# Causal attention in a transformer block: work divided anew between score units, value products, PSUM banks and the mask's engine

## The chip, the core and the metric

The kernel runs on one core of one Trainium2 chip. The metric is the device time of one execution in microseconds (us). Three executions of the kernel before took 1255.05, 1256.25 and 1257.87 us; the median is 1256.25 us.

## What is computed

The reference is one block with adaptive layer norm: compressed attention with 16 heads over 2048 tokens of width 256, then a gated layer whose weights are integers with scales. Cut to what the change touches:

```python
scores = jnp.einsum('bhqd,bhkd->bhqk', query, key) * scale
causal = jnp.tril(jnp.ones((S, S), dtype=jnp.bool_))
scores = jnp.where(causal[None, None, :, :], scores, -1000000000.0)
attn = jax.nn.softmax(scores, axis=-1)
out = jnp.einsum('bhqk,bhkd->bhqd', attn, value)
```

## The kernel before

Three blocks run one behind the other: `prepare` (norms, keys, the common value matrix), `attend` (the 16 heads) and `last_layers`. The change is in `attend`.

The 2048 queries are 16 tiles of 128. Tile i needs the keys up to its own, so its scores are i+1 blocks of 128 keys. They are cut into **units** of up to 512 keys, which fill one PSUM bank: 1 unit for tiles 0 to 3, 2 for tiles 4 to 7, 3 for tiles 8 to 11, 4 for tiles 12 to 15, `NU` = 40 units in a head. The last unit of a tile holds its diagonal block. A unit passes through these steps:

- `score` (TensorE, L793, L794, L797): three matmuls (a split into high and low parts) into one of five banks `scores0` to `scores4`, unit v into bank v mod 5. It waits for the exponentials of unit v-5 (`exp_done`). On a diagonal block a bf16 matmul of the identity with the mask is added (L796).
- `maximum` (VectorE, L861; L859 where a tile is one unit; L864 joins the units of a tile).
- `exponentials` (ScalarE, L937), which need the maximum of the whole tile, into `prob`.
- turning (TensorE, L825): one 128x128 transpose for each block, into a bank `work`.
- moving the turned unit to SBUF, `pt`: even units by ScalarE (`move_even`, L953), odd ones by VectorE (`move_odd`, L873).

Four query tiles are a group (a "chunk"). Once all its units are moved, `values` (L813) multiplies its turned probabilities with `vals`, whose 64 columns fill half of the array; the matmuls of successive key blocks go to the two halves of the array and of the bank. ScalarE takes the lower half out (`low_rows`, L945) and VectorE adds it to the upper one (`take_outputs`, L881). `pt` has two buffers, so that the first two moves into one wait for the value product two groups earlier (`pv_done`). Each head also projects the next head's queries in four parts (`QP_AFTER`, L779 to L781; GpSimd rotates and splits them), and GpSimd scales the outputs (L1003).

The order is written out by hand. `step(h, v)` of each engine turns or moves unit v, and tables say how far ahead the others are: `LEAD_S`, `LEAD_M` and `LEAD_E` for scores, maxima and exponentials, `QP_AFTER` and `PV_BEFORE` for projections and value products. Numbers of 40 and more belong to the next head. The three banks `work0` to `work2` go round in one order of use (`bank_order`) over turned units, projections and value products; each use waits until the third one before it has been taken out.

Of the kernel before, what the change touches and what calls it, by code (L numbers as in the profile page):

```python
# [9 lines left out]
BF16 = mybir.dt.bfloat16  # L10
# [5 lines left out]
P = 128  # L16
# [25 lines left out]
LEAD_S = {1: [6], 2: [7, 6], 3: [5, 5, 5], 4: [7, 6, 6, 7]}  # L42
LEAD_M = {1: [5], 2: [6, 6], 3: [5, 6, 5], 4: [7, 6, 6, 6]}
LEAD_E = {1: [3], 2: [4, 3], 3: [2, 3, 3], 4: [3, 4, 3, 4]}
MAXIMA_LAST = {3: [1, 2], 4: [1]}
# [6 lines left out]
QP_AFTER = {9: 0, 17: 1, 26: 2, 38: 3}  # L52
DVE_CHUNKS = 2
PV_BEFORE = {7: 0, 23: 1, 34: 2, 42: 3}


def width(v):

    i = TILE_OF[v % NU]
    return min(CH, (i + 1) * P - (v % NU - FIRST[i]) * CH)  # L60


def chunk_of(v):

    return TILE_OF[v % NU] // TPC + NC * (v // NU)

# [34 lines left out]
def bank_order():  # L101

    uses = [("q", c - NC) for c in range(NC)]
    for v in range(START + NU):
        if v >= START and v in PV_BEFORE:
            uses.append(("o", PV_BEFORE[v]))
# [7 lines left out]
BANK = {use: n % WBANKS for n, use in enumerate(USES)}  # L114
BEFORE = {use: USES[n - WBANKS] for n, use in enumerate(USES) if n >= WBANKS}
assert (NU + 2 * NC) % WBANKS == 0
assert all(USES[-k] == ("t", START + NU - k) for k in range(1, WBANKS + 1))


def adaln_block(nc, x, w_cq, q_scale, w_qn, w_qr, w_ckv, kv_scale, w_kn, w_v, w_kr, w_o,  # L120
# [5 lines left out]
    with ExitStack() as whole:  # L126
# [8 lines left out]
        identb = alloc(whole, "identb", [P, P], BF16)  # L135
        maskb = alloc(whole, "maskb", [P, P], BF16)
# [40 lines left out]
def prepare(nc, g, alloc):  # L177
# [4 lines left out]
    ident, identb, maskb, mod, eps, kvs = (g[k] for k in ("ident", "identb", "maskb", "mod", "eps", "kvs"))  # L182
# [4 lines left out]
    with ExitStack() as ctx:  # L187
# [45 lines left out]
        mk32 = sb("mk32", [P, P])  # L233
# [23 lines left out]
        consts_ready = sem("consts_ready")  # L257
# [48 lines left out]
        def _(sp):  # L306
            sp.dma_start(ident[:, :], ident_in).then_inc(s_small, 16)
            sp.dma_start(mk32[:, :], mask_in).then_inc(s_small, 16)
# [49 lines left out]
        def _(dve):  # L358
# [9 lines left out]
            did(dve.tensor_copy(identb[:, :], ident[:, :]))  # L368
            did(dve.tensor_copy(maskb[:, :], mk32[:, :]), consts_ready)
# [286 lines left out]
def attend(nc, g, alloc):  # L656
# [4 lines left out]
    ident, identb, maskb = g["ident"], g["identb"], g["maskb"]  # L661
# [3 lines left out]
    with ExitStack() as ctx:  # L665
# [18 lines left out]
        pt = [sb(f"pt{b}", [P, n, CH]) for b, n in ((0, 12), (1, 16))]  # L684
# [13 lines left out]
        scored = sem("scored")  # L698
        unit_max = sem("unit_max")
# [15 lines left out]
        def transposed(v):  # L715

            i, n = TILE_OF[v % NU], width(v) // P
            j0, r = (v % NU - FIRST[i]) * TPC, i % TPC
            return pt[(i // TPC) % 2][:, j0:j0 + n, r * P:(r + 1) * P]
# [5 lines left out]
        parked = pt[0][:, TPC:12, :]  # L725
# [21 lines left out]
        def outputs(c):  # L747
            return wbank[BANK[("o", c)]]
# [14 lines left out]
        def _(pe):  # L763
            def bank_free(h, use, last=False):

                kind, n = BEFORE[use]
                if last and (kind == "q" or kind == "t" and n >= NU):
                    return
                if kind == "t":
                    wait_moved(pe, h, n)  # L770
                elif kind == "q":
                    pe.wait_ge(q_taken, after(h, NC, NC + n + 1))
                else:
                    pe.wait_ge(o_taken, after(h, NC, 1 + n + 1))
# [8 lines left out]
            def score(h, v):  # L783
# [7 lines left out]
                b, k0 = sbank[u % SBANKS], (u - FIRST[i]) * CH  # L791
# [7 lines left out]
            def values(h, c, at_end=False):  # L799

                last = FIRST[TPC * c + 3] + UNITS[TPC * c + 3] - 1
                kind, n = BEFORE[("o", c)]
                if kind == "t" and not (at_end and n >= NU):
                    last = max(last, n)
                else:
                    bank_free(h, ("o", c), at_end)
                wait_moved(pe, h, last - 1)
                wait_moved(pe, h, last)
                full = TPC * c
                for j in range(full + TPC):  # L810
# [4 lines left out]
                ins.then_inc(pv_done, 1)  # L815

            def step(h, v, last=False):
                if v >= START and v in PV_BEFORE:
                    values(h, PV_BEFORE[v], last)
# [17 lines left out]
            for c in range(NC):  # L837
                if c >= WBANKS:
                    pe.wait_ge(q_taken, c - WBANKS + 1)
                project(wbank[c % WBANKS], c, wq_hi[:, 0, :], wq_lo[:, 0, :])  # L840
# [11 lines left out]
        def _(dve):  # L852
            def maximum(h, v):
# [13 lines left out]
            def move_odd(h, v):  # L867
# [3 lines left out]
                if starts_chunk(v) or starts_chunk(v - 1):  # L871
                    dve.wait_ge(pv_done, after(h, NC, chunk_of(v) + 1))
                dve.tensor_copy(transposed(v), turned_bank(v)).then_inc(odd_moved, 1)  # L873

            def take_outputs(h, c):
                dve.wait_ge(on_ready, after(h, NC, c + 1))
                dve.wait_ge(tmp_ready, after(h, NC, c + 1))
                q0 = low_from(c)
                if q0:
                    dve.tensor_copy(oraw[:, c * CH:c * CH + q0], outputs(c)[0:KVR, 0:q0])  # L880
                dve.tensor_tensor(oraw[:, c * CH + q0:(c + 1) * CH], outputs(c)[0:KVR, q0:CH], tmp[:, q0:CH],  # L881
                                  ALU.add).then_inc(o_taken, 1)

            def step(h, v, last=False):
# [19 lines left out]
                if v >= START and v in PV_BEFORE:  # L904
                    take_outputs(h, PV_BEFORE[v])
# [18 lines left out]
            for c in range(NC - 2, NC):  # L924
                cols = slice(c * CH, (c + 1) * CH)
                dve.wait_ge(o_taken, NC * (NH - 1) + 1 + c + 1)
# [3 lines left out]
        def _(act):  # L930
# [9 lines left out]
            def low_rows(h, c):  # L940

                act.wait_ge(pv_done, after(h, NC, 2 + c + 1))
                act.wait_ge(o_taken, after(h, NC, 1 + c))
                q0 = low_from(c)
                act.activation(tmp[:, q0:CH], outputs(c)[KVR:P, q0:CH], ACT.Copy).then_inc(tmp_ready, 1)  # L945

            def move_even(h, v):
# [3 lines left out]
                if starts_chunk(v) or starts_chunk(v - 1):  # L951
                    act.wait_ge(pv_done, after(h, NC, chunk_of(v) + 1))
                act.activation(transposed(v), turned_bank(v), ACT.Copy).then_inc(even_moved, 1)  # L953

            def step(h, v, last=False):
# [7 lines left out]
                if v >= START and v in PV_BEFORE:  # L963
                    low_rows(h, PV_BEFORE[v])
# [3 lines left out]
            for c in range(NC):  # L968
                act.wait_ge(qp_done, c + 1)
                act.activation(first_y[c][:, :], wbank[c % WBANKS][:, :], ACT.Copy).then_inc(q_taken, 1)  # L970
# [11 lines left out]
        def _(pool):  # L982
# [15 lines left out]
            def norm_outputs(h, chunks):  # L998
                pool.wait_ge(rb_loaded, after(h, 16, 16))
                for c in chunks:  # L1000
                    cols = slice(c * CH, (c + 1) * CH)
                    pool.wait_ge(o_taken, after(h, NC, 1 + c + 1))
# [474 lines left out]
```

## Time and profile before

| | |
|---|---|
| median of three executions | 1256.25 us |
| the profiled execution | 1256.34 us |
| its span, first to last instruction | 1254.6 us |
| mean granted TensorE clock | 0.974 of full |
| busy in the span: TensorE matmul, VectorE, ScalarE, GpSimd | 94%, 62%, 58%, 47% |

Busy shares are means over three blocks with different limits. A start and a length in the timeline are us from the span's start; matmuls overlap, so that the distance between two starts, not a length, tells what one costs.

### The profile page before, as it was taken

Reading aid. Unit: us, or ns where it says so; the run is one execution under the profiler, and the core shown is the slowest. Engines: PE = TensorE matmul, PEld = TensorE weight load, DVE = VectorE, ACT = ScalarE, POOL = GpSimd, SP = SyncE. Lnnn points to the kernel's source line nnn. Section 1 sums busy time; section 2 is a strip of 40 time slices with the busy share of each in tenths; the row PEclk is TensorE's granted clock in tenths of the full one; section 3 lists DMA queues with packets and bytes.
Section 4 is the critical chain, followed back from the end, with each engine's and each line's share of the span. In section 5 each row is a group of like instructions: output and inputs, shape, how many; then the busy total and the mean of one; then the engine's idle time right before and its main releaser. Section 6 shows DMA issues by size and latency. Waiting matters only on the chain. (4 is left out here: it accounts for less than half of the span.)

```text
span 1254.6 us, 22182 instructions
## 1 busy us (share of the span) xinstructions
PE 1180.7 (94%) x6874; PEld 867.9 (69%) x6874; DVE 775.0 (62%) x1671; ACT 730.0 (58%) x1888; POOL 589.2 (47%) x511
## 2 busy tenths in 40 slices
PE   5859999999999999999999999999999999599997
PEld 5737676767676767676767676767777776387886
DVE  3887565657575757575757575656566565466664
ACT  2637575757575757575757575756666666254221
POOL 2537474656565565655656474746565540100000
PEclk8879999999999999999999999999999999799999
DMA  9220010000000000000010101010101010550000
GB/s 264 68 70 1 2 33 15 19 17 17 17 17 17 17 17 17 17 17 21 13 30 4 34 0 34 0 34 0 34 0 34 0 34 1 179 191 1 18 17 33
DMA packets 23161, 42.36 MB, mean 34 GB/s; under 512 B 5920, under 2 KB 15776, under 8 KB 20704
## 3 DMA queue, kind: packets, MB, share of 16 engines
q1 hardware_dynamic: 22496, 39.16, 11.7%
q0 software_dynamic: 640, 2.88, 0.8%
q8 instruction: 14, 0.23, 0.1%
q14 instruction: 11, 0.09, 0.0%
HBM read 31.42 MB, written 10.62 MB: 34 GB/s over the span
## 5 line engine op out<-in xcount | busy, mean ns | idle before, releaser
L861 DVE TENSOR_REDUCE mx<-scores 128x1 f32<-128x512 f32 (+2 forms) x576 | 350.2, 619 | 161.6 <-PE scores L797 155.0
L937 ACT ACTIVATE prob<-scores,nm 128x512 f32<-128x512 f32 (+3 forms) x640 | 395.6, 626 | 88.2 <-DVE nm L864 78.1
L825 PE MATMUL work<-ident,prob 128*128 128x128 f32 x2176 | 327.4, 276 | 11.9 <-ACT prob L937 6.9
L825 PEld LDWEIGHTS work<-ident,prob 128*128 128x128 f32 x2176 | 258.5, 141 | 73.4 <-issue 19.2
L953 ACT ACTIVATE pt<-work 128x512 f32<-128x512 f32 (+2 forms) x320 | 179.3, 560 | 202.6 <-PE work L825 200.7
L793 PE MATMUL scores<-k_hi,q_hi 128*128 128x512 f32 (+3 forms) x640 | 273.5, 427 | 9.4 <-DVE q_lo L745 6.4
L797 PE MATMUL scores<-k_hi,q_lo 128*128 128x512 f32 (+3 forms) x640 | 253.3, 396 | 0.0
L813 PE MATMUL work<-pt,vals 128*64 128x512 f32 (+3 forms) x1280 | 247.8, 533 | 0.9 <-DVE pt L873 0.9
L733 POOL TENSOR_TENSOR yc<-y,cosr 64x512 f32<-64x512 f32 x60 | 77.0, 1283 | 336.7 <-ACT y L962 336.7
L794 PE MATMUL scores<-k_lo,q_hi 128*128 128x512 f32 (+3 forms) x640 | 233.8, 365 | 0.0
L813 PEld LDWEIGHTS work<-pt,vals 128*64 128x64 f32 x1280 | 100.9, 136 | 143.6 <-issue 130.7
L873 DVE COPY pt<-work 128x512 f32<-128x512 f32 (+3 forms) x320 | 184.2, 576 | 16.8 <-PE work L825 16.3
L793 PEld LDWEIGHTS scores<-k_hi,q_hi 128*128 128x128 f32 x640 | 121.8, 190 | 25.2 <-DVE q_lo L745 7.6
L797 PEld LDWEIGHTS scores<-k_hi,q_lo 128*128 128x128 f32 x640 | 124.1, 194 | 16.4
L937 ACT ACTIVATION_READ_ACCUMULATOR prob<-scores,nm 128x1 f32 x640 | 132.5, 207 | 0.0
L794 PEld LDWEIGHTS scores<-k_lo,q_hi 128*128 128x128 f32 x640 | 122.9, 192 | 3.7
L881 DVE TENSOR_TENSOR oraw<-work,tmp 64x384 f32<-64x384 f32 (+1 forms) x64 | 41.3, 645 | 116.3 <-ACT tmp L945 116.3
L1003 POOL TENSOR_TENSOR sinr<-oraw,cosr 64x512 f32<-64x512 f32 x62 | 78.7, 1298 | 70.6 <-DMA cosr<-rl_scratch 70.6
L745 POOL TENSOR_TENSOR q_lo<-y,q_hi 128x512 fp32r<-128x512 f32 x60 | 76.8, 1279 | 4.7
L735 POOL TENSOR_TENSOR ys<-y,sinr 32x512 f32<-32x512 f32 x60 | 76.6, 1277 | 4.7
L741 POOL TENSOR_TENSOR q_hi<-y,zeros 128x512 fp32r<-128x512 f32 x60 | 76.6, 1276 | 4.7
L737 POOL TENSOR_TENSOR ys<-y,sinr 32x512 f32<-32x512 f32 x60 | 76.5, 1275 | 4.7
(202 smaller groups left out, 1257.0 us busy)
## 6 DMA issues: line engine op xcount, KB each, us to landing
cosr<-rl_scratch SPq DMA_DIRECT2D x16, 512.0 KB, 4.7
ot_scratch<-sinr SPq DMA_DIRECT2D x16, 512.0 KB, 4.2
ot<-ot_scratch SPq DMA_DIRECT2D x16, 512.0 KB, 8.8
xs<-in_L_attn_x_dram SPq DMA_DIRECT2D x4, 512.0 KB, 14.7
xn<-in_L_attn_W_o_dram SPq DMA_DIRECT2D x1, 2048.0 KB, 8.3
x<-in_L_attn_x_dram SPq DMA_DIRECT2D x1, 2048.0 KB, 13.0
out_dram<-res SPq DMA_DIRECT2D x4, 512.0 KB, 2.9
z<-in_L_attn_W_dq_nope_dram POOLq DMA_DIRECT2D x1, 1024.0 KB, 7.2
```

The source lines that it names most:

```text
L733: eng.tensor_tensor(yc[rot, :], y[rot, :], cosr[rot, cols], ALU.mult).then_inc(chain, 1)
L745: eng.tensor_tensor(q_lo[:, cols], y[:, :], q_hi[:, cols].bitcast(F32), ALU.subtract).then_inc(q_ready, 1)
L793: pe.matmul(b[:, 0:n], q_hi[:, q], k_hi[:, k], start=True, stop=False)
L794: pe.matmul(b[:, 0:n], q_hi[:, q], k_lo[:, k], start=False, stop=False)
L797: pe.matmul(b[:, 0:n], q_lo[:, q], k_hi[:, k], start=False, stop=True).then_inc(scored, 1)
L813: ins = pe.matmul(outputs(c)[half * KVR:(half + 1) * KVR, q0:CH], vals[:, j, :], pt[c % 2][:, j, q0:CH], start=(j < 2), stop=(j >= full + 2))
L825: ins = pe.transpose(wbank[BANK[("t", v)]][:, k * P:(k + 1) * P], prob[:, v % SBANKS, k * P:(k + 1) * P], ident[:, :])
L861: dve.tensor_reduce(mx[:, i, k:k + 1], b, AX_X, ALU.max).then_inc(unit_max, 1)
L873: dve.tensor_copy(transposed(v), turned_bank(v)).then_inc(odd_moved, 1)
L937: act.activation(prob[:, v % SBANKS, 0:n], sbank[v % SBANKS][:, 0:n], ACT.Exp, bias=nm[:, i:i + 1], accum_out=lsum[:, i, k:k + 1]).then_in ...
L953: act.activation(transposed(v), turned_bank(v), ACT.Copy).then_inc(even_moved, 1)
L1003: pool.tensor_tensor(on[:, cols], oraw[:, cols], rb[:, cols], ALU.mult).then_inc(on_ready, 1)
```

## The change

- `UNITS` stays, but the blocks of a tile are spread evenly (`blocks_of`): tile 4 is 384+256 keys and no longer 512+128, tile 8 is 384+384+384 and no longer 512+512+128.
- The mask is added on VectorE, on the 128 columns of the diagonal block in its score bank, ahead of that unit's maximum and with a wait between the two (`masked`). The bf16 matmul and its two bf16 tables are gone.
- `work0` and `work1` are for turned units alone and alternate; `work2` is for value products and projections.
- Groups are a table (four of four tiles). The third group's value product runs in two pieces, before units 26 and 30 are turned; the fourth's before unit 45, which is unit 5 of the next head. `LOW_AT` and `TAKE_AT` give ScalarE's and VectorE's places by themselves.
- In `values` the half of the array is `j % 2` for each key block j, where the last two blocks of a group were the other way round.
- The leads, `MAXIMA_LAST` and the projections' places have other numbers.

```diff
-LEAD_S = {1: [6], 2: [7, 6], 3: [5, 5, 5], 4: [7, 6, 6, 7]}
...
+LEAD_S = {1: [6], 2: [7, 3], 3: [6, 6, 6], 4: [6, 6, 6, 7]}
...
-QP_AFTER = {9: 0, 17: 1, 26: 2, 38: 3}
+QP_AFTER = {11: 0, 21: 1, 32: 2, 40: 3}
...
-PV_BEFORE = {7: 0, 23: 1, 34: 2, 42: 3}
+PV_BEFORE = {9: (0, 0, 4), 17: (1, 0, 8), 26: (2, 0, 6), 30: (2, 6, 12), 45: (3, 0, 16)}
+LOW_AT = {9: 0, 17: 1, 30: 2, 45: 3}
+TAKE_AT = {9: 0, 18: 1, 30: 2, 45: 3}
...
+    each, more = divmod(i + 1, UNITS[i])
+    return [each + (k < more) for k in range(UNITS[i])]
...
-BANK = {use: n % WBANKS for n, use in enumerate(USES)}
...
+BANK = {use: n % (WBANKS - 1) for n, use in enumerate(TURNED)} | {use: WBANKS - 1 for use in OTHERS}
...
-                if u == FIRST[i] + UNITS[i] - 1:
-                    pe.matmul(b[:, n - P:n], identb[:, :], maskb[:, :], start=False, stop=False)
...
-                    half = j % 2 if j < full + 2 else (j + 1) % 2
-                    ins = pe.matmul(outputs(c)[half * KVR:(half + 1) * KVR, q0:CH], vals[:, j, :],
-                                    pt[c % 2][:, j, q0:CH], start=(j < 2), stop=(j >= full + 2))
...
+                    ins = pe.matmul(outputs(n)[j % 2 * KVR:(j % 2 + 1) * KVR, q0:tiles * P], vals[:, j, :],
+                                    probs(n)[:, j, q0:tiles * P], start=(j < 2), stop=(j >= full + tiles - 2))
...
+                if k == UNITS[i] - 1:
+                    dve.tensor_tensor(b[:, n - P:n], b[:, n - P:n], mask[:, :], ALU.add).then_inc(masked, 1)
+                    dve.wait_ge(masked, after(h, NT, i + 1 + NT * (v // NU)))
```

**Place 1, TensorE at the end of a head.** Before, from the last matmul of unit 39's scores (bank `scores4`) to the first of the next head's unit 0 (`scores0`):

```order
L797 MATMUL scores4<-k_hi,q_lo 128x512
L752 REGISTER_ALU
L825 MATMUL work0<-ident,prob 128x128 x4
L813 MATMUL work1<-pt0,vals 64x512 x9
L813 MATMUL work1<-pt0,vals 64x384
L813 MATMUL work1<-pt0,vals 64x256
L813 MATMUL work1<-pt0,vals 64x128
L752 REGISTER_ALU
L825 MATMUL work2<-ident,prob 128x128 x4
L790 REGISTER_ALU
L793 MATMUL scores0<-k_hi,q_hi 128x128
```

Now, from the same matmul to unit 1 of the next head (`scores1`):

```order
L854 MATMUL scores4<-k_hi,q_lo 128x512
L804 REGISTER_ALU
L879 MATMUL work0<-ident,prob 128x128 x4
L849 REGISTER_ALU
L852 MATMUL scores0<-k_hi,q_hi 128x128
L853 MATMUL scores0<-k_lo,q_hi 128x128
L854 MATMUL scores0<-k_hi,q_lo 128x128
L879 MATMUL work1<-ident,prob 128x128 x3
L849 REGISTER_ALU
L852 MATMUL scores1<-k_hi,q_hi 128x256
L853 MATMUL scores1<-k_lo,q_hi 128x256
L854 MATMUL scores1<-k_hi,q_lo 128x256
```

The third group's value product (`pt0`) stood behind unit 39's scores and now stands earlier; two turned units and one small score unit are all that is left between unit 39's scores and those of the next head's unit 1.

**Place 2, TensorE around the fourth group's value product.** Before, with unit 2 of the next head's scores (`scores2`) ahead of it and the turning of unit 2 behind it:

```order
L790 REGISTER_ALU
L793 MATMUL scores2<-k_hi,q_hi 128x256
L794 MATMUL scores2<-k_lo,q_hi 128x256
L796 MATMUL scores2<-maskb,identb 128x128
L797 MATMUL scores2<-k_hi,q_lo 128x256
L813 MATMUL work2<-pt1,vals 64x512 x13
L813 MATMUL work2<-pt1,vals 64x384
L813 MATMUL work2<-pt1,vals 64x256
L813 MATMUL work2<-pt1,vals 64x128
L752 REGISTER_ALU
L825 MATMUL work0<-ident,prob 128x128 x3
```

Now, with unit 11's scores (`scores1`) ahead of it and the turning of unit 5 behind it:

```order
L854 MATMUL scores0<-k_hi,q_lo 128x512
L849 REGISTER_ALU
L852 MATMUL scores1<-k_hi,q_hi 128x512
L853 MATMUL scores1<-k_lo,q_hi 128x512
L854 MATMUL scores1<-k_hi,q_lo 128x512
L831 REGISTER_ALU
L866 MATMUL work2<-pt1,vals 64x512 x13
L866 MATMUL work2<-pt1,vals 64x384
L866 MATMUL work2<-pt1,vals 64x256
L866 MATMUL work2<-pt1,vals 64x128
L879 MATMUL work1<-ident,prob 128x128 x2
```

The product itself is the same in columns; it stands three units later.

**Place 3, ScalarE around the same product** (`tmp` is what it takes out of it, `pt` the moved units). Before:

```order
L937 ACTIVATE prob,lsum<-scores3,nm 128x512 [waits max_ready]
L950 REGISTER_ALU
L953 ACTIVATE pt0<-work0 128x128 [waits pv_done,turned]
L936 REGISTER_ALU
L937 ACTIVATE prob,lsum<-scores4,nm 128x512 [waits max_ready]
L950 REGISTER_ALU
L953 ACTIVATE pt0<-work0 128x3x128 [waits turned]
L945 ACTIVATE tmp<-work2 64x512 [waits o_taken,pv_done]
L937 ACTIVATE prob,lsum<-scores0,nm 128x128
```

Now:

```order
L1006 REGISTER_ALU
L1009 ACTIVATE pt1<-work0 128x3x128 [waits pv_done,turned]
L992 REGISTER_ALU
L993 ACTIVATE prob,lsum<-scores3,nm 128x512 [waits max_ready]
L1001 ACTIVATE tmp<-work2 64x512 [waits o_taken,pv_done]
```

The move of unit 4, the first into `pt1` for the next head, waits for `pv_done` of this product, and it now stands ahead of the product's own copy to `tmp`, with the exponentials of unit 8 between them.

**VectorE at unit 39, now:** the mask stands between the score and its maximum.

```order
L910 REGISTER_ALU
L912 TENSOR_TENSOR scores4<-scores4,mask 128x128 [waits scored]
L913 REGISTER_ALU
L917 TENSOR_REDUCE mx<-scores4 128x1 [waits masked]
L919 REGISTER_ALU
L920 TENSOR_REDUCE nm<-mx 128x1 [waits unit_max]
L944 TENSOR_REDUCE l<-lsum 128x12 [waits exp_done]
L910 REGISTER_ALU
L912 TENSOR_TENSOR scores0<-scores0,mask 128x128 [waits scored]
L913 REGISTER_ALU
L915 TENSOR_REDUCE nm<-scores0 128x1 [waits masked]
```

## Rows read from the trace of the kernel before

**Rows 1.** The page: busy us of each engine, share of the span, instructions.

```profile
PE 1180.7 (94%) x6874; PEld 867.9 (69%) x6874; DVE 775.0 (62%) x1671; ACT 730.0 (58%) x1888; POOL 589.2 (47%) x511
```

**Rows 2.** One head: start:end and length, busy us by engine, granted TensorE clock, DMA.

```profile
475.00:536.25 61.25, 60.41 (x367) 43.14 (x365) 37.85 (x82) 39.75 (x110) 36.13 (x30) 1.00 0.08 19
```

**Rows 3.** TensorE timeline: start us, length us, then the idle time before and its releaser.

```profile
467.63 0.63 PE L825 MATMUL work<-ident,prob 128*128 128x128 f32 x4 [0.29 <-DVE oraw L881]
...
528.90 0.63 PE L825 MATMUL work<-ident,prob 128*128 128x128 f32 x4 [0.29 <-DVE oraw L881]
...
500.55 0.44 PE L793 MATMUL scores<-k_hi,q_hi 128*128 128x384 f32 x1 [0.20 <-ACT prob L937]
```

**Rows 4.** TensorE timeline: a masked unit and an unmasked one, 512 columns.

```profile
469.03 0.39 PE L794 MATMUL scores<-k_lo,q_hi 128*128 128x512 f32 x1
...
469.62 0.71 PE L825 MATMUL work<-ident,prob 128*128 128x128 f32 x5
...
470.40 0.40 PE L794 MATMUL scores<-k_lo,q_hi 128*128 128x512 f32 x1
...
470.86 0.40 PE L793 MATMUL scores<-k_hi,q_hi 128*128 128x512 f32 x1
```

**Rows 5.** TensorE timeline: masked units of 128, 256 and 384 columns, then a wait.

```profile
511.63 0.27 PE L794 MATMUL scores<-k_lo,q_hi 128*128 128x128 f32 x1
511.74 0.23 PE L796 MATMUL scores<-maskb,identb 128*128 128x128 bf16 x1
...
511.93 0.52 PE L825 MATMUL work<-ident,prob 128*128 128x128 f32 x3
...
512.40 0.28 PE L794 MATMUL scores<-k_lo,q_hi 128*128 128x256 f32 x1
512.52 0.23 PE L796 MATMUL scores<-maskb,identb 128*128 128x128 bf16 x1
...
512.94 0.34 PE L794 MATMUL scores<-k_lo,q_hi 128*128 128x384 f32 x1
513.12 0.23 PE L796 MATMUL scores<-maskb,identb 128*128 128x128 bf16 x1
...
513.92 0.63 PE L825 MATMUL work<-ident,prob 128*128 128x128 f32 x4 [0.34 <-ACT prob L937]
```

**Rows 6.** TensorE timeline: the value products of groups 0, 2 and 3.

```profile
471.65 1.30 PE L813 MATMUL work<-pt,vals 128*64 128x512 f32 x8
...
506.41 4.73 PE L813 MATMUL work<-pt,vals 128*64 128x512 f32 x24
...
519.89 6.45 PE L813 MATMUL work<-pt,vals 128*64 128x512 f32 x32
```

**Rows 7.** Groups by line and shape: busy us, mean ns of one, idle before.

```profile
L861 DVE TENSOR_REDUCE mx<-scores 128x1 f32<-128x512 f32 x432 | 293.0, 687 | 131.3 <-PE scores L797 124.8 <-issue 0.3
...
L953 ACT ACTIVATE pt<-work 128x384 f32<-128x384 f32 x32 | 16.1, 503 | 98.5 <-PE work L825 98.5
...
L861 DVE TENSOR_REDUCE mx<-scores 128x1 f32<-128x128 f32 x48 | 13.5, 281 | 12.0 <-PE scores L797 12.0
```

**Rows 8.** Timelines: last score of tile 14, its maxima, first exponential, next score.

```profile
562.32 0.42 PE L797 MATMUL scores<-k_hi,q_lo 128*128 128x384 f32 x1
...
562.77 0.56 DVE L861 TENSOR_REDUCE mx<-scores 128x1 f32<-128x384 f32 x1 [0.77 <-PE scores L797]
563.37 0.16 DVE L864 TENSOR_REDUCE nm<-mx 128x1 f32<-128x4 f32 x1
...
563.56 0.69 ACT L937 ACTIVATE prob<-scores,nm 128x512 f32<-128x512 f32 x1 [0.85 <-DVE nm L864]
...
564.39 0.50 PE L793 MATMUL scores<-k_hi,q_hi 128*128 128x512 f32 x1
```

**Rows 9.** Timelines: ScalarE behind a value product, VectorE's three maxima in a row.

```profile
473.08 0.49 ACT L945 ACTIVATE tmp<-work 64x384 f32<-64x384 f32 x1 [0.89 <-PE work L813]
...
556.84 1.60 DVE L861 TENSOR_REDUCE mx<-scores 128x1 f32<-128x512 f32 x3
```

More of the change, by code:

```diff
@@ L134, in adaln_block @@
         ident = alloc(whole, "ident", [P, P], F32)
-        identb = alloc(whole, "identb", [P, P], BF16)
-        maskb = alloc(whole, "maskb", [P, P], BF16)
+        mask = alloc(whole, "mask", [P, P], F32)
         mod = alloc(whole, "mod", [P, 12], F32)
@@ L683, in attend @@
         prob = sb("prob", [P, SBANKS, CH])
-        pt = [sb(f"pt{b}", [P, n, CH]) for b, n in ((0, 12), (1, 16))]
+        pt = [sb(f"pt{b}", [P, PT_COLS[b]]) for b in range(2)]
+        parked = pt[0][:, TPC * CH:(TPC + NC + 1) * CH].rearrange("p (k n) -> p k n", n=CH)
         mx = sb("mx", [P, NT, 4])
@@ L698, in attend @@
         scored = sem("scored")
+        masked = sem("masked")
         unit_max = sem("unit_max")
@@ L764, in bank_free @@
             def bank_free(h, use, last=False):
+                if use not in BEFORE:
+                    return
                 kind, n = BEFORE[use]
-                if last and (kind == "q" or kind == "t" and n >= NU):
+                if last and kind == "t" and n >= NU:
+                    return
+                if last and kind == "q":
+                    earlier = [m for k, m in OTHERS[:OTHERS.index(use)] if k == "o"]
+                    if earlier:
+                        pe.wait_ge(o_taken, after(h, NG, 1 + earlier[-1] + 1))
                     return
@@ L773, in bank_free @@
                 else:
[L774 removed]
+                    pe.wait_ge(o_taken, after(h, NG, 1 + n + 1))
             def project(b, c, wh_hi=wh_hi, wh_lo=wh_lo):
@@ L794, in score, with values @@
                 pe.matmul(b[:, 0:n], q_hi[:, q], k_lo[:, k], start=False, stop=False)
-                if u == FIRST[i] + UNITS[i] - 1:
-                    pe.matmul(b[:, n - P:n], identb[:, :], maskb[:, :], start=False, stop=False)
                 pe.matmul(b[:, 0:n], q_lo[:, q], k_hi[:, k], start=False, stop=True).then_inc(scored, 1)
[L799 to L810, printed above, removed]
+            def values(h, n, j0, j1, at_end):
+                full, tiles = GROUPS[n]
+                if j0 == 0:
+                    last = group_units(n)[1]
+                    bank_free(h, ("o", n), at_end)
+                    wait_moved(pe, h, last - 1)
+                    wait_moved(pe, h, last)
+                for j in range(j0, j1):
                     q0 = max(0, j - full) * P
-                    half = j % 2 if j < full + 2 else (j + 1) % 2
-                    ins = pe.matmul(outputs(c)[half * KVR:(half + 1) * KVR, q0:CH], vals[:, j, :],
-                                    pt[c % 2][:, j, q0:CH], start=(j < 2), stop=(j >= full + 2))
-                ins.then_inc(pv_done, 1)
+                    ins = pe.matmul(outputs(n)[j % 2 * KVR:(j % 2 + 1) * KVR, q0:tiles * P], vals[:, j, :],
+                                    probs(n)[:, j, q0:tiles * P], start=(j < 2), stop=(j >= full + tiles - 2))
+                if j1 == full + tiles:
+                    ins.then_inc(pv_done, 1)
             def step(h, v, last=False):
                 if v >= START and v in PV_BEFORE:
-                    values(h, PV_BEFORE[v], last)
+                    values(h, *PV_BEFORE[v], last)
                 if last and v >= NU:
```

121 lines of the change are left out of this document (71 added, 50 removed).

## Prediction

> **What bounds the kernel now.** The page comes first. TensorE is busy for 94% of the span and no other engine for more than 62% [rows 1]. But a mean over three blocks is no limit, so I took one head out of the loop. It lasts 61.25 us: the same wait, with the same 0.29 us, stands at 467.63 and at 528.90 [rows 3]. In it TensorE is busy for 60.41 us at the full granted clock, VectorE for 37.85, ScalarE for 39.75, GpSimd for 36.13 [rows 2]. So TensorE's own stream of instructions sets the head, and the 0.84 us that are left are its waits. A wait costs more than its idle time, as the pipe refills: from the mask matmul at 513.12 to the turning at 513.92 are 0.80 us, where a masked last pass of 384 columns takes 0.18 + 0.13 = 0.31 (both worked out below), so 0.34 us of idle time cost 0.49 [rows 5]. With 0.15 for each of some five waits, the waits cost 0.84 + 0.75 = 1.6 us a head and the stream without them is 59.65 us. Two of the waits are for the bank of a value product (0.44 at 528.90 and, though the row names ScalarE, 0.49 at 513.92, where the turned unit takes the bank that the third group's product had) [rows 3, 5]; the rest is for exponentials, as at 500.55 [rows 3].
>
> The Trainium skill (Trainium Kernel Development and Optimization, Performance Expectations) says that matmul busy time is a bad measure of distance to the limit and that the busy share of weight loads is a good one. Weight loads are busy for 43.14 of the 61.25 us, 70% [rows 2], which by that rule would leave room on TensorE; the starts in [rows 4] follow each other with no hole, so I count by starts.
>
> **The change, part by part, in us a head.** Everything up to "new waits" is TensorE's stream, counted from start to start.
>
> *Mask off TensorE.* From the second pass of a masked unit to the next instruction behind it are 469.62 - 469.03 = 0.59; of an unmasked one 470.86 - 470.40 = 0.46 [rows 4]. The mask costs 0.13, though its matmul starts only some 0.04 ahead of the next: behind so short a matmul the next weights are not yet in. For a unit of 128 columns it is 0.30 (511.63 to 511.93) against two passes of 0.11, so 0.08 [rows 5]. Sixteen diagonal units, four of them of 128 columns: 12 x 0.13 + 4 x 0.08 = **-1.85**.
>
> *Equal units.* A pass costs 0.23 for 512 columns, 0.18 for 384 (512.94 to 513.12), 0.12 for 256 (512.40 to 512.52), and 0.11 for 128 (511.63 to 511.74), no less than for 256 [rows 4, 5]. Of one pass, 512+128 to 384+256 saves 0.04 to 0.05 (tile 4), 512+512+128 to three of 384 saves 0.03 to 0.04 (tiles 8 and 12), 512+256 to 384+384 costs 0.01 (tiles 5, 9, 13). In all some 0.1 a pass, three passes: **-0.3**. VectorE and ScalarE handle the same columns in as many instructions.
>
> *Halves of the array.* The products of groups 2 and 3 differ by four full key blocks and 6.45 - 4.73 = 1.72 [rows 6]: two blocks, one in each half, take 0.86, so a half needs 0.86 for 512 columns and 0.215 for 128. The last four blocks have 512, 384, 256 and 128 columns. Before, the halves got 512+128 and 384+256, both 640: 1.07, and the product of group 0, which is only this, takes 1.30 with its ends [rows 6]. Now they get 512+256 = 768 and 384+128 = 512, and the fuller half ends 0.21 later. Nothing hides that: the next instruction needs the whole array. Four groups: **+0.85**.
>
> *The product in two pieces.* Each entry and exit of a product costs what group 0's shows over its columns, 1.30 - 1.07 = 0.23 [rows 6]: **+0.25**.
>
> *Waits that go.* With a bank of their own, products and turned units no longer wait for each other, and the tables move the rest: all of the **-1.6** is taken off here, and what comes is counted afresh.
>
> *VectorE.* The mask add is not in the trace. The nearest row is the maximum over 128 columns, 281 ns [rows 7]. The bounds are that, and twice that if writing back to the bank costs as much again. I take 0.29. Sixteen of them are 4.6 us, 37.85 to 42.5 of 61: still no bound over a head. But each lies in a chain.
>
> *New waits, place 1: the end of a head.* The chain from a tile's last score to its first exponential and the score that needs the bank is in [rows 8]: the maximum starts 0.03 after the matmul's end (562.32 + 0.42 to 562.77), the joining 0.05 after, the exponential 0.03 after the joining's end (563.53 to 563.56), and the next score 0.14 after the exponential (564.25 to 564.39). Put 0 where unit 33 is turned. The scores of unit 39 take 0.70, and their last matmul's end, 0.40 after its start at 0.46, is 0.86. Mask 0.90 to 1.19, maximum (687 ns [rows 7]) 1.22 to 1.91, joined at 2.10, exponentials of unit 36 2.13 to 2.82, so unit 41's scores can start at 2.96. TensorE has before them only unit 39 (0.70), unit 34 (turned in 0.44), unit 40 (0.35), unit 35 (0.44): 1.93. It waits **1.0**. Behind it stand unit 42's scores, which need the next exponentials (0.69 more, 3.64; TensorE is there at 3.31): **0.3**. ScalarE moves unit 34 only after both and unit 36 after two more, which holds unit 38's turning, now with two banks, by **0.15**. Before, the third group's product stood in this very place and covered the chain; now it stands earlier, at 26 and 30, where it covers the like chains of tiles 13 and 14.
>
> *Place 2: behind the fourth group's product.* ScalarE's move of unit 4 waits for that product's end, since it writes the buffer that the product reads, and lies ahead of everything else on ScalarE. ScalarE starts 0.2 after TensorE has gone on (473.08 against 472.9, where the row at 471.65 ends less 0.07) [rows 6, 9] and the move of 384 columns takes 503 ns [rows 7]: free at 0.7, with 0.14 for the signal 0.84. TensorE turns unit 5 in 0.27 and then needs that bank for unit 6: **0.55**.
>
> *Place 3: tile 12.* VectorE comes out of the second product with maxima of units 23 to 27, two moves, a mask and a copy in one row; in such a row one of 512 columns takes 0.60, as three take 1.60 with the last one's end [rows 9]. The exponentials of unit 24 then end some 0.4 after TensorE wants its bank for unit 29: **0.4**.
>
> Places that I walked through and found covered: unit 13's move, the projections, the products' own bank, GpSimd (36 of 61 busy, its work the same), SyncE (nothing moved but with the value products). For what I did not see, **0.25**. New waits: 1.45 + 0.55 + 0.4 + 0.25 = **+2.65**.
>
> Sum: -1.85 - 0.3 + 0.85 + 0.25 - 1.6 + 2.65 = **0.0** us a head. The loop has 15. In the last head there is no next one, so place 1's and 2's waits are not new; it gains about 1.5. Against them I put as much for the bounds all lying upward (mask add, moves that come late). The sum is made against the profiled execution's 1256.34 us (span 1254.6), 0.1 above the median, so it predicts **1256 us**: what the mask and the bank give back goes into the uneven halves and into chains that lost their cover.
>
> **The rivals.** Within 0.2% (2.5 us) a measurement can't tell from no change.
>
> *A, balance, as above:* 45%. 1256, own range 1246 to 1267, since new waits between 2.0 and 3.3 us a head move it by -10 to +10.
>
> *B, slower: two banks for turned units.* A unit's bank must be moved out before the second unit behind it is turned, where it was the third. A row with a move late by one VectorE operation of 0.6, which three banks forgave, then stops TensorE. If that comes twice a head, the price is 1.2 x 15 = 18 us: 1274. It decides from where new waits exceed 2.65 + 0.2. For it: 4.6 us more on VectorE and ScalarE's three exponentials in a row. Against it: the moves now stand ahead of the maxima. 27%.
>
> *C, faster: the chains are covered.* If places 2 and 3 and the unseen part don't come and place 1 costs its 1.45, a head is 1.2 shorter: 1238. For it: the busy shares leave VectorE and ScalarE a third of a head. 23%.
>
> *D, TensorE's stream is not the bound.* Then taking 1.05 us net off it brings nothing, and only the difference of the waits, 2.65 - 1.6, counts: +16, 1272. This is where the skill's rule on weight loads would lead. Against it: starts without holes [rows 4]. 5%.
>
> **Numbers.** Faster: 13 of A's 45 points and C's 23: 0.36. Same: 18 of A's and 1 of the rest: 0.19. Slower: 0.45. The range 1239 to 1277 leaves out the half of C below 1238 and the tail of B.
>
> **What would show it.** The head's period stays within 0.7 of 61.25. TensorE's busy time falls by about 1 us a head, no L796 is left. Group 0's product grows from 1.30 to 1.51. Idle time before the scores (released by the exponentials) grows to 15 us and more over the span, and stands behind unit 40; ScalarE waits some 6 us in L1009 ahead of a move. Idle time released by `oraw` is gone. The mask add takes 0.27 to 0.33. Wrong would be: a clock that falls below 1.00 in the loop, an add of 0.5, or idle time at turned units (L879) above 1 us a head, which is B.

## The result, and the profile after

The changed kernel takes 1266.0 us (median of four executions, 1265.15 to 1266.81) against 1256.2 for the one before: the ratio is 1.0077, 95% interval 1.0059 to 1.0094. It is slower by 10 us; the prediction was 1256, "no change". The time lies inside the range (1239 to 1277) and in the own range of rival A, but the sum came out at no change where there was a loss.

The page of the changed kernel: busy us, share of the span and instructions of each engine, the granted clock in 40 slices, and the group of the mask add (busy us, mean ns of one, idle time before and its releaser).

```profile
PE 1176.8 (93%) x6618; PEld 863.5 (68%) x6618; DVE 854.0 (68%) x1925; ACT 725.5 (57%) x1888; POOL 588.4 (47%) x511
...
PEclk8779999999999999999999999999999999699999
...
L912 DVE TENSOR_TENSOR scores<-scores,mask 128x128 f32<-128x128 f32 x256 | 74.3, 290 | 9.8 <-PE scores L854 5.7
```

TensorE issues 256 matmuls fewer (the masks) and its granted clock is 1.00 of full in a head of the loop, as before. The add takes 290 ns, as taken. VectorE grew by 79 us against [rows 1], 74.3 of them the add, and is still not the fullest engine.

One head of the changed kernel, in the columns of [rows 2]:

```profile
475.00:536.81 61.81, 60.10 (x350) 42.73 (x349) 42.87 (x98) 39.43 (x109) 36.11 (x30) 1.00 0.08 17
```

TensorE is busy 0.31 us less and the head is 0.56 longer. From the first turning of unit 10 in the first head to the same in the last one are 918.3 us before and 927.1 after, 15 heads of 61.22 and of 61.81. So the loop brings +8.9 us. From there to the last value product's start are 41.7 and 43.3 us, +1.6. The start of the loop is 0.3 later and what follows the last product 0.7 shorter. Together +10.0, the difference of the spans (1254.6 and 1264.6).

All the waits of TensorE over 0.1 us in that head (its timeline; start, length, then idle time and releaser):

```profile
498.02 0.50 PE L852 MATMUL scores<-k_hi,q_hi 128*128 128x512 f32 x1 [0.32 <-ACT prob L993]
...
517.40 0.39 PE L852 MATMUL scores<-k_hi,q_hi 128*128 128x256 f32 x1 [1.05 <-ACT prob L993]
...
535.37 0.55 PE L879 MATMUL work<-ident,prob 128*128 128x128 f32 x3 [0.29 <-ACT pt L1009]
```

These are the three places of the prediction: tile 12 (place 3), unit 41's scores at the end of the head (place 1), unit 6 behind the fourth product (place 2). The two waits of [rows 3] and the one of [rows 5] are gone.

Place 1 as a chain, from the timelines of TensorE, VectorE and ScalarE of the same kernel:

```profile
514.89 0.39 PE L854 MATMUL scores<-k_hi,q_lo 128*128 128x512 f32 x1
...
515.84 0.51 PE L879 MATMUL work<-ident,prob 128*128 128x128 f32 x3
```

```profile
515.32 0.30 DVE L912 TENSOR_TENSOR scores<-scores,mask 128x128 f32<-128x128 f32 x1
515.65 0.69 DVE L917 TENSOR_REDUCE mx<-scores 128x1 f32<-128x512 f32 x1
516.38 0.16 DVE L920 TENSOR_REDUCE nm<-mx 128x1 f32<-128x4 f32 x1
```

```profile
516.57 0.69 ACT L993 ACTIVATE prob<-scores,nm 128x512 f32<-128x512 f32 x1 [1.79 <-DVE nm L920]
517.15 0.19 ACT L993 ACTIVATION_READ_ACCUMULATOR prob<-scores,nm 128x1 f32 x1
```

Unit 39's last score ends at 515.28. Mask, maximum, join and one exponential take 1.98 us, and TensorE starts unit 41 at 517.40, when its own work has been done since 516.35. The Trainium skill (Perfetto Trace Analysis, Optimization Strategy) reads a gap that repeats, on the engine that should be saturated, as a possible sign that memory for the next tile is short. The trace agrees: what is missing is a free score bank, and the gap is 1.05 us in every head.

Place 2 on ScalarE, and the product on TensorE that ends in front of it:

```profile
528.05 6.65 PE L866 MATMUL work<-pt,vals 128*64 128x512 f32 x32
534.64 0.44 PE L879 MATMUL work<-ident,prob 128*128 128x128 f32 x2
```

```profile
534.82 0.49 ACT L1009 ACTIVATE pt<-work 128x384 f32<-128x384 f32 x1 [7.52 <-PE work L866]
```

ScalarE stands for 7.5 us, longer than the whole product (6.65), and this costs TensorE only the 0.29 at its end.

The products of groups 0 and 1, where [rows 6] has 1.30 for group 0:

```profile
539.29 1.50 PE L866 MATMUL work<-pt,vals 128*64 128x512 f32 x8
...
548.91 3.22 PE L866 MATMUL work<-pt,vals 128*64 128x512 f32 x16
```

Each whole product is 0.20 to 0.22 longer, the third one's two pieces together too.

**How waits are counted below.** For each TensorE instruction I took the distance from the start of the one before, less the shortest usual distance (5th percentile) for the same three shapes in a row. The excess, summed over a head without the smallest pieces (some 0.02 us and less), holds the idle time and what a wait costs besides ("the refill"). It is 1.62 us a head before and 3.19 after. So the stream itself went from 59.60 to 58.62. A wait that comes in every head at a row of shapes found nowhere else in that kernel escapes this count. With the shortest distances taken over all kernels of this document, and pieces under 0.05 left out, the waits go from 1.5 to 3.2 and the distances without any excess fall by 1.1 and not 1.0: the count holds to about a tenth.

### The profile page after: what moved, and what is told of

It reads as the page before. It is cut to its first block and busy times, and to the rows that moved or that the text cites. A ratio compares the mean times of both kernels' runs of the same rounds, so it can differ in the third digit from the quotient of the medians.

```text
span 1264.6 us, 22211 instructions
## 1 busy us (share of the span) xinstructions
PE 1176.8 (93%) x6618; PEld 863.5 (68%) x6618; DVE 854.0 (68%) x1925; ACT 725.5 (57%) x1888; POOL 588.4 (47%) x511
## 5 line engine op out<-in xcount | busy, mean ns | idle before, releaser
L917 DVE TENSOR_REDUCE mx<-scores 128x1 f32<-128x512 f32 (+1 forms) x576 | 348.2, 619 | 102.9 <-PE scores L854 92.6
L879 PE MATMUL work<-ident,prob 128*128 128x128 f32 x2176 | 340.5, 277 | 8.1 <-ACT pt L1009 7.0
L879 PEld LDWEIGHTS work<-ident,prob 128*128 128x128 f32 x2176 | 262.5, 141 | 100.7 <-issue 35.8
L852 PE MATMUL scores<-k_hi,q_hi 128*128 128x512 f32 (+3 forms) x640 | 278.3, 435 | 30.3 <-ACT prob L993 21.7
L929 DVE COPY pt<-work 128x384 f32<-128x384 f32 (+2 forms) x320 | 193.3, 604 | 161.8 <-PE work L879 161.8
L1009 ACT ACTIVATE pt<-work 128x512 f32<-128x512 f32 (+2 forms) x320 | 171.3, 535 | 200.0 <-PE work L866 112.8
L866 PE MATMUL work<-pt,vals 128*64 128x512 f32 (+3 forms) x1280 | 264.6, 535 | 0.9 <-DVE pt L929 0.9
L854 PE MATMUL scores<-k_hi,q_lo 128*128 128x512 f32 (+3 forms) x640 | 233.1, 364 | 0.0
L854 PEld LDWEIGHTS scores<-k_hi,q_lo 128*128 128x128 f32 x640 | 121.1, 189 | 13.6
L912 DVE TENSOR_TENSOR scores<-scores,mask 128x128 f32<-128x128 f32 x256 | 74.3, 290 | 9.8 <-PE scores L854 5.7
```

The costliest lines, as they stand in the source:

```text
L852: pe.matmul(b[:, 0:n], q_hi[:, q], k_hi[:, k], start=True, stop=False)
L866: ins = pe.matmul(outputs(n)[j % 2 * KVR:(j % 2 + 1) * KVR, q0:tiles * P], vals[:, j, :], probs(n)[:, j, q0:tiles * P], start=(j < 2), sto ...
L879: ins = pe.transpose(wbank[BANK[("t", v)]][:, k * P:(k + 1) * P], prob[:, v % SBANKS, k * P:(k + 1) * P], ident[:, :])
L917: dve.tensor_reduce(mx[:, i, k:k + 1], b, AX_X, ALU.max).then_inc(unit_max, 1)
```

## The experiments

Times are medians, with the ratio to the kernel before, run on the same chip, and its 95% interval.

**1. Equal halves in the changed kernel.**

```diff
+                    half = j % 2 if j < full + 2 else (j + 1) % 2
-                    ins = pe.matmul(outputs(n)[j % 2 * KVR:(j % 2 + 1) * KVR, q0:tiles * P], vals[:, j, :],
+                    ins = pe.matmul(outputs(n)[half * KVR:(half + 1) * KVR, q0:tiles * P], vals[:, j, :],
```

> The changed kernel with the last two key blocks of each value product back on the other halves of the array (512+128 and 384+256 columns). Ledger theory: 0.21 us less for each of 64 products, 13.3 us off the changed kernel's 1266.0: 1252.7 us, a ratio of 0.997 to the kernel before; group 0's product shrinks by 0.21, all waits stay. Rival, the shorter products only lay bare chains of maxima and exponentials: over 1260 us, with longer idle times ahead of scores.

Measured: 1253.35 us, 0.9975 [0.9965, 0.9985]. This one line turns the loss into a small gain over the kernel before. The head is 61.00 us, 0.81 shorter. Group 0's product is back at its old length and place 1 waits as before:

```profile
472.60 1.30 PE L867 MATMUL work<-pt,vals 128*64 128x512 f32 x8
...
511.87 0.39 PE L852 MATMUL scores<-k_hi,q_hi 128*128 128x256 f32 x1 [1.05 <-ACT prob L994]
```

**2. Uneven halves in the kernel before** (its line `half = ...` becomes `half = j % 2`).

```diff
-                    half = j % 2 if j < full + 2 else (j + 1) % 2
+                    half = j % 2
```

> The kernel before with nothing changed but the halves: each block j goes to half j mod 2. Ledger theory: 64 products each 0.21 us longer, nothing hides it: 1256.2 + 13.3 = 1269.5 us, ratio 1.0106. Rival, the longer product lets ScalarE and VectorE catch up and saves waits elsewhere (1.6 us a head are waits): 1260 to 1264.

Measured: 1268.32 us, 1.0102 [1.0085, 1.0119], a head of 62.07, with the waits unchanged (1.56 a head). Undone in one kernel and done in the other, the halves are worth 12 to 13 us, 0.8 a head. TensorE's stream sets the head in both kernels, or this would not have come out whole: rival D falls.

**3. Only the mask on VectorE, in the kernel before.**

```diff
-                if u == FIRST[i] + UNITS[i] - 1:
-                    pe.matmul(b[:, n - P:n], identb[:, :], maskb[:, :], start=False, stop=False)
...
+                if k == UNITS[i] - 1:
+                    dve.tensor_tensor(b[:, n - P:n], b[:, n - P:n], mask[:, :], ALU.add).then_inc(masked, 1)
+                    dve.wait_ge(masked, after(h, NT, i + 1 + NT * (v // NU)))
```

> The kernel before with nothing changed but the mask, which is added on VectorE. Ledger theory: 1.85 us a head off TensorE, and 0.32 us more in each tile's chain; the trace of before shows scores of units 33 to 38 starting 0.14 to 0.29 us after the exponentials they wait for, so two or three tiles give back about 0.4 us each: 1256.2 - 16 x 0.6 = about 1247 us. Rival, the mask on VectorE is what made the change slower: 1260 us and more.

Measured: 1256.68 us, 1.0003 [0.9993, 1.0013]. A miss of 10 us: I had expected something to be left of the gain, and nothing was; it isn't the 1260 and more of the rival either. The stream lost its 1.85 us a head and the waits rose from 1.6 to some 3.5. The largest are behind the last tile and at the banks of the products:

```profile
515.38 0.63 PE L819 MATMUL work<-ident,prob 128*128 128x128 f32 x4 [0.67 <-ACT prob L934]
...
530.36 0.63 PE L819 MATMUL work<-ident,prob 128*128 128x128 f32 x4 [0.43 <-DVE oraw L878]
```

**4. The mask back on TensorE, in the changed kernel** (the edit of 3 in reverse).

```diff
+                if u == FIRST[i] + UNITS[i] - 1:
+                    pe.matmul(b[:, n - P:n], identb[:, :], maskb[:, :], start=False, stop=False)
```

> The changed kernel with the mask back on TensorE as a bf16 matmul. Ledger theory: 1.85 us a head more on TensorE; place 1's wait 0.45 shorter and place 3's about 0.3, so 1266 + 16 x 1.1 = 1284 us. Rival, VectorE's longer chain is the cause of the loss: 1256 to 1266 us.

Measured: 1280.97 us, 1.0198 [1.0181, 1.0215], a head of 62.85. The stream gets its 1.85 back and the waits fall by 0.9, since the add leaves place 1's chain:

```profile
524.54 0.39 PE L856 MATMUL scores<-k_hi,q_hi 128*128 128x256 f32 x1 [0.64 <-ACT prob L996]
```

So in the new arrangement of order, banks and units the move of the mask is worth 15 us, and in the old one nothing. Which of the three makes the difference, no run separates.

**5. Units of 512 and a rest, in the changed kernel.**

```diff
-    each, more = divmod(i + 1, UNITS[i])
-    return [each + (k < more) for k in range(UNITS[i])]
+    return [min(TPC, i + 1 - TPC * k) for k in range(UNITS[i])]
```

> The changed kernel with the units cut as before (512 keys and a rest). Ledger theory: 0.3 us a head more on TensorE and nothing else: 1266.0 + 4.8 = 1271 us. Rival, equal units matter for the tables' fit, as a first unit of 512 keys delays each chain: 1276 us and more.

Measured: 1272.48 us, 1.0133 [1.0116, 1.0150]: 6.5 us over the changed kernel, 0.48 a head, where the ledger had 0.3 for the passes. Of it 0.08 is waits, net: unit 4, now 512 columns, holds up place 2 for longer, and other waits are shorter:

```profile
537.67 0.65 PE L878 MATMUL work<-ident,prob 128*128 128x128 f32 x4 [0.51 <-ACT pt L1008]
```

**6. The banks apart from the rest:** the old tables, units, mask, halves and whole products, but `work2` for products and projections and two banks for turned units.

```diff
-BANK = {use: n % WBANKS for n, use in enumerate(USES)}
+BANK = {use: n % (WBANKS - 1) for n, use in enumerate(TURNED)} | {use: WBANKS - 1 for use in OTHERS}
```

> The kernel before (its units, its tables, mask on TensorE, balanced halves, whole products before units 7, 23, 34 and 42) with one part of the change: products and projections in a bank of their own and two banks for turned units. Ledger theory: 0.93 us a head of waits for a product's bank go, but the trace of before shows four units a head whose move ends 0.15 to 0.70 us after the second unit behind has begun to be turned; these now wait, about 2.3 us with the signal: 1256 + 16 x 1.3 = 1277 us. Rival, the own bank alone is a gain: 1241 us.

Measured: 1277.55 us, 1.0167 [1.0150, 1.0184]. With the old order, two banks for turned units cost 21 us. TensorE now waits for VectorE's moves:

```profile
467.78 0.41 PE L885 MATMUL work<-ident,prob 128*128 128x128 f32 x2 [0.41 <-DVE pt L932]
...
488.75 0.63 PE L885 MATMUL work<-ident,prob 128*128 128x128 f32 x4 [0.67 <-DVE pt L932]
...
493.49 0.41 PE L885 MATMUL work<-ident,prob 128*128 128x128 f32 x2 [0.40 <-DVE pt L932]
```

That is rival B's mechanism, and it is real. In the changed kernel it hardly shows. Its tables put the moves ahead of the maxima, which is the likely reason; no run changes the tables alone.

**7. Equal halves, and the fourth product before unit 44.** It aims at place 2: the product then stands ahead of unit 4's turning, so that the move of unit 4 finds it ended.

```diff
-PV_BEFORE = {9: (0, 0, 4), 17: (1, 0, 8), 26: (2, 0, 6), 30: (2, 6, 12), 45: (3, 0, 16)}
+PV_BEFORE = {9: (0, 0, 4), 17: (1, 0, 8), 26: (2, 0, 6), 30: (2, 6, 12), 44: (3, 0, 16)}
```

(`LOW_AT` and `TAKE_AT` likewise.)

> The changed kernel with balanced halves, and the fourth group's product before unit 44 is turned, no longer 45, so that ScalarE's move of unit 4 is not queued ahead of the product it waits for. Place theory: place 2's wait (0.29 idle, 0.6 with the refills) goes and nothing comes: 1253.35 - 15 x 0.6 = 1244 us. Rival, the wait moves on to the next exponentials, since ScalarE now copies the product ahead of unit 8's: 1251 to 1254 us.

Measured: 1252.07 us, 0.9969 [0.9958, 0.9979]: 1 us gained (0.07 us a head in the traces) where 9 were expected. The old wait went, and another stands one unit further. The time is the rival's, but its mechanism isn't: the releaser is a move on VectorE and not an exponential. First TensorE, then VectorE:

```profile
529.91 0.96 PE L880 MATMUL work<-ident,prob 128*128 128x128 f32 x7 [0.65 <-DVE pt L930]
```

```profile
528.52 0.69 DVE L918 TENSOR_REDUCE mx<-scores 128x1 f32<-128x512 f32 x1
529.24 0.15 DVE L921 TENSOR_REDUCE nm<-mx 128x1 f32<-128x2 f32 x1
529.34 0.42 DVE L930 COPY pt<-work 128x256 f32<-128x256 f32 x1
```

VectorE moves unit 5 only behind the mask and maximum of unit 11.

**8. The same, and the third product in three pieces** (before units 26, 30 and 34), to cover place 1.

```diff
-PV_BEFORE = {9: (0, 0, 4), 17: (1, 0, 8), 26: (2, 0, 6), 30: (2, 6, 12), 44: (3, 0, 16)}
+PV_BEFORE = {9: (0, 0, 4), 17: (1, 0, 8), 26: (2, 0, 4), 30: (2, 4, 8), 34: (2, 8, 12), 44: (3, 0, 16)}
-QP_AFTER = {11: 0, 21: 1, 32: 2, 40: 3}
+QP_AFTER = {11: 0, 21: 1, 35: 2, 42: 3}
```

> As the run before, and the third group's product in three pieces, before units 26, 30 and 34, projections 2 and 3 behind units 35 and 42. Place theory: the piece at 34 stands between unit 39's scores and unit 41's and covers place 1 (1.3 to 1.5 us a head); the pieces at 26 and 30 still cover their chains; an entry and an exit more cost 0.25: 1244 - 15 x 1.2 = 1226 us. Rival, cover taken from 26 and 30 opens the chains of tiles 13 and 14: 1240 us and more.

Measured: 1285.73 us, 1.0236 [1.0219, 1.0254], waits 5.0 a head: the largest miss, 60 us. Place 1 is gone, and the chains of tiles 13 and 14 stay covered, so the rival's mechanism didn't come. But product and projections share one bank now, and close together they wait for its being emptied (and the fourth product for `y`, below):

```profile
525.48 0.50 PE L838 MATMUL work<-nq_hi,wh_hi 128*128 128x512 f32 x1 [1.10 <-DVE oraw L939]
...
527.81 0.50 PE L852 MATMUL scores<-k_hi,q_hi 128*128 128x512 f32 x1 [0.48 <-ACT prob L994]
```

**9. Equal halves, and projections 2 and 3 later,** to put a projection into place 1.

```diff
-QP_AFTER = {11: 0, 21: 1, 32: 2, 40: 3}
+QP_AFTER = {11: 0, 21: 1, 34: 2, 41: 3}
```

> The changed kernel with balanced halves and projection 2 moved from behind unit 32 to behind unit 34, into place 1 (projection 3 from 40 to 41, so that GpSimd is done with the one before). Place theory: 0.70 us of TensorE's work that is done anyway now lies inside the wait of place 1 (1.3 us there in the trace), so 1253.35 - 15 x 0.7 = 1243 us, and the idle time ahead of unit 1's scores falls from 1.05 to about 0.35. Rival, place 1 is set by another chain than the one from unit 39's scores and moves along: 1251 to 1254 us.

Measured: 1281.65 us, 1.0212 [1.0195, 1.0229]. Place 1's idle time fell to 0.50 (0.35 had been worked out), and 1.70 us came 11 us later. Neither the theory nor its rival had that. TensorE, then ScalarE:

```profile
522.56 0.39 PE L852 MATMUL scores<-k_hi,q_hi 128*128 128x256 f32 x1 [0.50 <-ACT prob L994]
...
533.86 0.55 PE L880 MATMUL work<-ident,prob 128*128 128x128 f32 x3 [1.70 <-ACT pt L1010]
```

```profile
523.55 0.60 ACT L1019 ACTIVATE y<-work 128x512 f32<-128x512 f32 x1
...
532.38 0.60 ACT L1019 ACTIVATE y<-work 128x512 f32<-128x512 f32 x1 [1.81 <-POOL q_lo L797]
```

GpSimd had not finished projection 2 when ScalarE wanted to hand it projection 3. Its six instructions on one take 8.1 us (524.23 to 532.28 here), and ScalarE was ready for the second copy at 530.57, 7.0 us behind the start of the first. In ScalarE's queue the exponentials and moves stood behind that copy. GpSimd is busy for 36 of 63 us, and still decides: two projections must lie further apart than its work on one.

**10. Equal halves, and the third product whole, before unit 34.**

```diff
-PV_BEFORE = {9: (0, 0, 4), 17: (1, 0, 8), 26: (2, 0, 6), 30: (2, 6, 12), 45: (3, 0, 16)}
+PV_BEFORE = {9: (0, 0, 4), 17: (1, 0, 8), 34: (2, 0, 12), 45: (3, 0, 16)}
```

> The changed kernel with balanced halves and the third group's product whole, at its old place before unit 34. Place theory: place 1 is covered (-1.5 us a head, and -0.25 for the second entry), but the chains of tiles 13 and 14, which the two pieces covered, now stop TensorE for some 0.8 us each: 1253.35 + 15 x (1.6 - 1.75) = about 1251 us, with idle time ahead of units 33 and 37. Rival, the two pieces were never needed there: 1227 us.

Measured: 1262.98 us, 1.0060 [1.0043, 1.0076]. Place 1 is covered, as before the change. In its stead:

```profile
501.27 0.50 PE L852 MATMUL scores<-k_hi,q_hi 128*128 128x512 f32 x1 [0.71 <-ACT prob L994]
506.38 0.50 PE L852 MATMUL scores<-k_hi,q_hi 128*128 128x512 f32 x1 [0.71 <-ACT prob L994]
...
518.20 0.63 PE L880 MATMUL work<-ident,prob 128*128 128x128 f32 x4 [0.70 <-DVE pt L930]
```

Each of the tiles 12 to 15 has a chain like place 1's, and the product covers the one where it stands. Two pieces cover two chains and leave place 1 open; the whole product covers place 1 and leaves the two open. That much was expected. The third wait wasn't: a turned unit stands behind VectorE's move, and VectorE makes that move after its copy of the whole product. From start to start it costs 0.86 us a head, about the 12 us between the expected 1251 and the measured time.

**11. Experiments 7 and 9 together, with the maximum of a second unit behind the move.**

```diff
-MAXIMA_LAST = {3: [1], 4: [1, 2, 3]}
+MAXIMA_LAST = {2: [1], 3: [1], 4: [1, 2, 3]}
```

> As d_q34 and the fourth group's product before unit 44, with VectorE's move ahead of its maxima at the second unit of tiles 4 to 7, since the trace of the run at 44 shows 0.65 us of wait for VectorE's move of unit 5 behind unit 11's maximum. Queue theory: both waits behind that product go, 1243 - 15 x 0.55 = 1235 us. Rival, the wait moves once more, to the exponentials behind unit 11's maximum: 1241 to 1244 us.

Measured: 1262.35 us, 1.0045 [1.0029, 1.0062], where 1235 was expected and 1241 to 1244 by the rival. The move is in time now and place 1 has its 0.49, but the copy of projection 3 still comes late, and this time the product in the same bank waits:

```profile
525.60 6.45 PE L867 MATMUL work<-pt,vals 128*64 128x512 f32 x32 [0.88 <-ACT y L1019]
```

**12. Experiment 7 with that line of `MAXIMA_LAST` alone** (projections as in the change).

> The kernel after with equal halves, the fourth product ahead of unit 44, and one maximum more moved behind VectorE's move of a turned unit, in the rows of tiles with two units. In the version without this last edit (ratio 0.9969) TensorE waited 0.65 us ahead of unit 7's turning for VectorE's move of unit 5, which stood behind the maximum of unit 11. If that wait is nothing but the order of the two on VectorE, it goes, the place keeps at most 0.1 us, and with a refill of 0.15 the head is 0.65 to 0.8 us shorter less what the later maxima cost: 1252.1 - 15 x 0.6 = 1243 us (ratio 0.990). The rival: waits only change their place, as they did in four runs before; the later maximum of unit 11 then holds ScalarE's exponentials and the scores of unit 16, with 0.3 to 0.7 us, and the time is 1248 to 1254 us. The releaser of the largest wait within 6 us behind the fourth product tells them apart.

Measured: 1245.63 us, 0.9916 [0.9903, 0.9930]: the fastest version, 10 us better than the kernel before and 20 better than the change. VectorE now moves unit 5 directly behind its copy of the product, at 527.99 where it was 529.34 (the product itself starts at 519.12 and 519.34), and TensorE turns unit 7 with no hole:

```profile
527.39 0.67 DVE L939 TENSOR_TENSOR oraw<-work,tmp 64x512 f32<-64x512 f32 x1
527.99 0.41 DVE L930 COPY pt<-work 128x256 f32<-128x256 f32 x1
```

```profile
528.71 0.34 PE L854 MATMUL scores<-k_hi,q_lo 128*128 128x384 f32 x1
528.89 0.92 PE L880 MATMUL work<-ident,prob 128*128 128x128 f32 x7
```

The wait's 0.77 with its refill went, and about 0.5 came back in small ones (0.21 ahead of a projection, 0.19 ahead of scores, and others), so the head is only 0.30 shorter, 60.63. Over the loop that is 4.6 us, all of the 4.2 between the two profiled executions; the rest of the 6.4 between the medians is within what executions of experiment 7's kernel differ by (1249.57 to 1253.81). Of the theory the wait's going held, and of the rival the coming of small ones; the time came out between them.

## Why the prediction missed

**What held.** The stream: 58.62 us a head, where -1.85 - 0.3 + 0.85 + 0.25 from 59.65 gives 58.60. An agreement to 0.02 is partly luck: the mask's own working gives -1.88 and not -1.85, equal units are worth 0.4 and not 0.3 (experiment 5), and the count holds only to a tenth. The halves: foretold 0.21 a product, group 0 from 1.30 to 1.51; measured 1.50, and 12 to 13 us in both directions. The Trainium skill (TensorEngine Tiling (Array Packing), Key Properties) says that tiles of the array operate independently. The rows agree: the fuller half alone sets the product's length, 1.50 against 1.30 for the same columns in all. The mask add has the price taken. The three waits stand where they were put, `oraw` releases none, and ScalarE stands in L1009 ahead of the product's end (7.5 us, where some 6 were forecast). One sign didn't come: TensorE's busy time fell by 0.31 us a head and not by about 1.

**What missed: the size of the term "new waits".** It was +2.65 and is 3.19. By its places, from the excess of the starts:

| | predicted | measured |
|---|---|---|
| place 1 (units 41, 42 and 38) | 1.45 | 1.53 |
| place 2 | 0.55 | 0.47 |
| place 3 | 0.4 | 0.59 |
| not seen | 0.25 | 0.60 |

Place 3 was half again as long, since its idle 0.32 drags a refill that I had not added. The unseen part is many small things: 0.14 ahead of another unit's scores, and about 0.4 in late starts without idle time, most of them one to several instructions behind a wait. I read these as a refill over several instructions where I counted one; no run shows that, and the cause of this part stays open. These 0.54 are nearly all of the loop's +0.59 a head; the stream has 0.02 of the rest, and the head before is 61.22 in the mean where I took 61.25.

**The second step that missed is the last head.** I wrote that "in the last head there is no next one", so that place 1 is no new wait there and it gains 1.5. It lost 1.6, which makes 3.1 us, and the 1.5 put against that gain for bounds lying upward covered only half of them. TensorE at the end of the last head, before:

```profile
1056.04 4.73 PE L813 MATMUL work<-pt,vals 128*64 128x512 f32 x24
1060.70 0.98 PE L825 MATMUL work<-ident,prob 128*128 128x128 f32 x7
1063.55 3.73 PE L825 MATMUL work<-ident,prob 128*128 128x128 f32 x16 [1.86 <-ACT prob L937]
1068.15 6.45 PE L813 MATMUL work<-pt,vals 128*64 128x512 f32 x32 [0.88 <-DVE pt L873]
```

And after:

```profile
1054.18 0.50 PE L852 MATMUL scores<-k_hi,q_hi 128*128 128x512 f32 x1 [0.75 <-ACT prob L993]
...
1074.26 3.73 PE L879 MATMUL work<-ident,prob 128*128 128x128 f32 x16 [2.57 <-ACT pt L1009]
1078.87 6.62 PE L866 MATMUL work<-pt,vals 128*64 128x512 f32 x32 [0.88 <-DVE pt L929]
```

Tile 15's chain runs from unit 39's scores to the turning of unit 36 as well as to the next head's scores, and before, the exponentials of units 36 and 37 ran under the third product (from 1056.63, the product from 1056.04 to 1060.77). After, that product stands earlier and the chain lies open: 2.57 in place of 1.86 (which stood behind ScalarE's copy of that product, at 1062.02), and 0.75 that is new ahead of unit 29's scores, which wait for tile 12's exponentials. From unit 10 of this head up to the fourth product the idle times grew by 1.4.

**The parts, as the runs price them.** From the change: halves back, -12.7 us; mask back, +15; old units back, +6.5. Terms of both signs nearly cancel, so an error of 0.5 us a head in one of them decided the sign.

**The rivals.** A is what happened, at the upper end of its own range, where it is slower and no longer "same". By the chances slower (0.45) was likelier than same (0.19), but the one number given was the middle of A. B's mechanism exists (experiments 6 and 7), but VectorE's moves hold up turned units for 1 us in all in the changed kernel, and its 18 us did not come. C asked places 2 and 3 not to come; they came. D is refuted by experiments 1 and 2: 0.81 us taken off TensorE's stream shortened the head by 0.81. Weight loads are busy for 69% of a head after the change and 70% before [rows 2], and yet the stream has no room but its waits.

What stays open: place 1. Filling it from elsewhere moved the waits in four versions (8 to 11), and none filled it at no cost. A sixth score bank, or a shorter chain from unit 39's score to its exponential, was not tried.

## What to carry to other kernels

Where one engine is nearly full, work taken off it pays only as far as the chains of the engines that take it over are covered by something: the same edit (the mask on VectorE) was worth 0 us in one arrangement of queues and banks and 15 in the other. When you write new addressing for work that two halves of the array share, add up the columns of each half first; that is one line here, and its 12.7 us are more than the whole loss of 10. Before an edit moves a step past others in a queue, look for what will wait behind it there (a copy for GpSimd held up exponentials for 1.8 us, a maximum held up a move for 0.65).

## What the runs showed of the hardware

- An add in place on a score bank, 128 columns, takes 290 ns in the mean, 9 ns more than the maximum over 128 columns, 281 [rows 7], which writes one column where the add writes 128.
- A wait of 0.3 us on TensorE costs some 0.5 to 0.6 from start to start, as the instructions behind it also start late: at 498.02, idle for 0.32, the excess is 0.59.
- An engine that is busy for 57% of a head (GpSimd) can stop one at 95% (TensorE), through a third one's queue: 1.81 us on ScalarE, 1.70 on TensorE (experiment 9).
